# B and C rows of a state-space scan: from TensorE products and ScalarE copies to transfers out of a DRAM scratch

## The chip, the cores and the metric

The kernel runs on all 8 cores of one Trainium2 chip. Each core computes one quarter of the tokens of one of two batch entries; the recurrent parts run in full on each core, and no core waits for another. The metric is the time of the slowest core in device microseconds (us). Engines are called PE (TensorE), ACT (ScalarE), DVE (VectorE), POOL (GpSimd) and SP (SyncE, which only issues transfers here).

## What is computed

The model is an LSTM over 1024 tokens, then a Mamba block, hyperbolic attention with feed-forward, and a gated feed-forward. The change lies in the Mamba block, which is, cut to what matters:

```python
def _mamba_forward(x, norm_w, W_in, conv_w, conv_b, W_x, w_dt, b_dt, A_log, D_param, W_out):
    ...
    ssm_params = xc @ W_x
    dt_raw = ssm_params[..., 0:1]
    Bp = ssm_params[..., 1:1 + D_STATE]
    Cp = ssm_params[..., 1 + D_STATE:]
    dt = jax.nn.softplus(dt_raw * w_dt + b_dt)
    A_bar = jnp.exp(dt[..., None] * A)
    Bx = dt[..., None] * Bp[:, :, None, :] * xc[..., None]
    ...
    def step(h, inp):
        a, bx, c = inp
        h = a * h + bx
        y = jnp.sum(h * c[:, None, :], axis=-1)
        return (h, y)
    ...
    y = y + xc * D_param
    y = y * jax.nn.silu(z)
    return y @ W_out + residual
```

The inner width is 512 channels, with 16 states each.

## The kernel before

**Tiling.** Tokens lie along the free axis, in two chunks of L = 512. The 512 channels are CI = 4 tiles of 128 partitions (c = 0 to 3). The chunk's 16 states are walked one by one: a *row* r = 16 j + n is state n of chunk j, so there are ROWS = 32 rows of four tiles, and a *slot* is one tile of one row, n * 4 + c within a chunk. For a row and a tile the steps are:

- ACT, `decay(r, c)` (L1110): exp(dt * A) into one of the two PSUM banks ps_a.
- DVE, `u_times_b(r)` (L1318): bx = u * B for tiles 0 to 2 in one instruction, reading the B row from PSUM (ps_r). POOL makes tile 3 (L1186), from a copy of the row in SBUF, b3.
- DVE, `tensor_tensor_scan` (L1351): hh = ps_a * hh + bx along the tokens. It waits for the decay, for bx, and for POOL to be done with the row before the last (hh has two rows).
- POOL (L1205): hc = hh * C, with the C row in SBUF, cb (three slots).
- PE (L997): adds hc to the bank ps_y[c] by an identity product, over the 16 states.

**Where the rows come from.** B and C of a chunk are 32 rows of one bank (`bc_bank`). DVE splits them into three bf16 parts (L1250 to L1261). PE then makes each row on all 128 partitions by a product with a selector, `b_row(r)` (L905) and `c_row(r)` (L915). Both write the same bank ps_r, so they take turns: `c_row(r)` waits until DVE has read B row r and ACT has copied it, `b_row(r + 2)` waits until ACT has copied C row r + 1. ACT makes both copies, `b_row` (L1102) and `c_row` (L1117).

**Order.** Each engine runs a list written out in the code, in the loop over r and c. ACT at c = 3: decay(r, 3), decay(r + 1, 0), then the copy of B row r + 1, which waits for bx(r + 1), then the front work of that slot; at c = 1 the copy of C row r follows the decay. DVE: at c = 2 of each row, behind its scan, bx of the next row. POOL: hc of tiles 0, 1, 2, then bx of the next row's tile 3, then hc of tile 3. PE: `b_row(r + 2)` at c = 3, `c_row(r + 1)` behind the product at c = 1; in row 16 `c_row(17)` comes first, ahead of `skip` (L924), the product that opens each bank for the new chunk and waits for DVE's `gate` on the old one.

**Other work in the same loop.** During chunk 0 the front of chunk 1 (projection, convolution, dt, u) is woven in by slot numbers, such as XC (DVE, xc, L1241), EXP and LN (ACT, L1076 and L1081, with a table load at L1058 in row 14), U (DVE, uu, L1277). During chunk 1 the output projection of chunk 0 is woven in: PE's `project` makes a token tile in three thirds, at slots PROJ, PROJ + 1 and PROJ + 2 (L937, L942), and DVE adds it at slot ADD (L1309):

```python
    GATE, PROJ, ADD = (1, 1, 2, 3), (8, 13, 18, 23), (12, 17, 22, 27)
```

SP has nothing to do in the block but two loads for a later stage, w_qkv and b_kv (`early`, L834), at its start.

## Time and profile before

| | |
|---|---|
| median of 3 runs | 713.72 us (713.49 to 714.7) |
| profiled execution, its own time | 717.43 us |
| its span on the slowest core (5) | 715.6 us |
| spans of all cores | 704.6 to 715.6 us |
| first to last scan on core 5 | 260.8 to 513.9 us; 253 us, as on the other cores, which start it 2.4 to 10.1 us earlier |
| busy in the whole span | PE 571.2, DVE 525.4, ACT 429.0, POOL 276.8 us |

How to read it. The whole-span shares mix stages: LSTM to about 230 us, the Mamba block from there to 529 us, attention and the feed-forwards after it. The change can act only in the Mamba block, so the views are asked for that stretch. In a row of the timeline the bracket at the end is how long the engine had been idle before, and what ended that. A wait is put down to what came last by the profile.

### The profile page before, as it was taken

The numbers are of one execution on the slowest core, as the hardware profiler recorded it, in microseconds if no ns is written. First come the engines' busy times: TensorE is split into PE (matmuls) and PEld (weight loads), VectorE is DVE, ScalarE is ACT, GpSimd is POOL, SyncE is SP. The second block draws the span as 40 slices with busy tenths as digits, with TensorE's granted clock in tenths as the row PEclk, the third lists the DMA queues.
The fourth block names the chain that finished last, engine by engine and source line by source line (L and its number), as shares of the span: only waits on it lengthen the run. The fifth ranks groups of instructions, "written<-read, shape, count | busy, mean of one in ns | idle before, by whom it ended". The sixth has DMA issues, their size and how long they took to land. (4 is left out here: it accounts for less than half of the span.)

```text
span 715.6 us, 17314 instructions; the slowest of 8 cores (704.6 to 715.6 us)
## 1 busy us (share of the span) xinstructions
PE 571.2 (80%) x6336; PEld 349.9 (49%) x6336; DVE 525.4 (73%) x1079; ACT 429.0 (60%) x1205; POOL 276.8 (39%) x295
## 2 busy tenths in 40 slices
PE   5988889999995987798666587888787489345896
PEld 2466579999993332243221234322263332234685
DVE  2748877666772679999998978999977876655422
ACT  2467777666883384575576444566535688553772
POOL 0200001111110129888687677899735300000332
PEclk9866588888997999999898799999999579859898
DMA  8430000000001000000000000000008950000000
GB/s 208 125 134 17 3 4 4 6 4 4 5 5 63 1 0 0 1 0 1 0 1 0 0 0 1 0 1 0 1 11 243 351 207 1 2 1 0 1 1 16
DMA packets 13102, 25.58 MB, mean 36 GB/s; under 512 B 3152, under 2 KB 7888, under 8 KB 12880
## 3 DMA queue, kind: packets, MB, share of 16 engines
q1 hardware_dynamic: 13008, 24.37, 10.8%
q8 instruction: 53, 0.87, 0.5%
q14 instruction: 41, 0.34, 0.2%
HBM read 24.11 MB, written 0.26 MB: 34 GB/s over the span
## 5 line engine op out<-in xcount | busy, mean ns | idle before, releaser
L1205 POOL TENSOR_TENSOR hc<-hh,cb 128x512 f32<-128x512 f32 x126 | 164.2, 1326 | 43.5 <-DVE hh L1351 37.4
L997 PE MATMUL ps_y<-hc,ident 128*128 128x512 f32 x256 | 139.7, 641 | 9.9 <-POOL hc L1205 7.7
L1110 ACT ACTIVATE ps_a<-dt,a_neg 128x512 f32<-128x512 f32 x128 | 88.5, 691 | 57.1 <-DVE hh L1351 55.1
L494 POOL TENSOR_TENSOR hf<-og,tc 128x62 f32<-128x62 f32 (+2 forms) x66 | 21.0, 319 | 163.7 <-ACT tc L478 114.4
L1351 DVE TENSOR_TENSOR_SCAN hh<-ps_a,bx 128x512 f32<-128x512 f32 x64 | 75.9, 1210 | 8.9 <-ACT ps_a L1110 6.7
L997 PEld LDWEIGHTS ps_y<-hc,ident 128*128 128x128 f32 x256 | 46.6, 199 | 66.8 <-POOL hc L1205 49.5
L1351 DVE TENSOR_TENSOR_SCAN hh<-ps_a,state,bx 128x512 f32<-128x512 f32 x64 | 77.6, 1263 | 0.2 <-DVE bx L1318 0.2
L1318 DVE TENSOR_TENSOR bx<-uu,ps_r 128x1536 f32<-128x1536 f32 x31 | 53.7, 1732 | 4.0 <-PE ps_r L905 4.0
L1186 POOL TENSOR_TENSOR bx<-uu,b 128x512 f32<-128x512 f32 x31 | 39.3, 1269 | 28.0 <-ACT b L1102 27.5
L392 PE MATMUL ps_o<-h,wq 128*128 128x32 f16 (+3 forms) x1216 | 48.6, 178 | 0.0
L507 DVE TENSOR_REDUCE pre<-ps_if 128x124 f32<-128x248 f32 (+1 forms) x64 | 27.1, 423 | 27.4 <-PE ps_if L425 27.3
L392 PE MATMUL ps_g<-h,wq 128*128 128x32 f16 (+1 forms) x1024 | 45.8, 177 | 0.0
L1102 ACT ACTIVATE b<-ps_r 128x512 f32<-128x512 f32 x31 | 18.5, 597 | 43.7 <-DVE bx L1318 43.7
L425 PE MATMUL ps_if<-h,wq 128*128 128x64 f16 (+1 forms) x1024 | 42.6, 197 | 0.0
L392 PEld LDWEIGHTS ps_o<-h,wq 128*128 128x128 f16 x1216 | 40.2, 98 | 0.1
L478 ACT ACTIVATE tc<-gates 128x60 f32<-128x60 f32 (+3 forms) x112 | 28.6, 255 | 19.1 <-DVE gates L547 13.1
L392 PEld LDWEIGHTS ps_g<-h,wq 128*128 128x128 f16 x1024 | 36.3, 97 | 0.0
L542 DVE SCALAR_TENSOR_TENSOR prod<-gates 128x120 f32<-128x120 f32 (+3 forms) x112 | 32.4, 289 | 5.1 <-ACT gates L452 4.7
L425 PEld LDWEIGHTS ps_if<-h,wq 128*128 128x128 f16 x1024 | 35.9, 100 | 0.1
L915 PE MATMUL ps_r<-bc_parts,sel 128*128 128x512 bf16 x32 | 12.5, 390 | 28.4 <-ACT b L1102 28.1
L2112 ACT ACTIVATE pt<-ps_s 128x1024 f32<-128x1024 f32 x32 | 29.5, 1156 | 1.4 <-PE ps_s L2088 1.4
L515 DVE TENSOR_TENSOR h<-ps_o,tc 128x60 f16<-128x60 f32 (+3 forms) x112 | 24.4, 218 | 7.3 <-ACT tc L478 2.6
(452 smaller groups left out, 1399.5 us busy)
## 6 DMA issues: line engine op xcount, KB each, us to landing
g_h<-in_h1T SPq DMA_DIRECT2D x1, 4096.0 KB, 26.5
g_h<-in_h2T SPq DMA_DIRECT2D x1, 4096.0 KB, 36.2
w_f<-in_w_f SPq DMA_DIRECT2D x2, 1024.0 KB, 10.7
w_ada<-in_w_ada SPq DMA_DIRECT2D x1, 1536.0 KB, 7.6
wh<-in_Wh SPq DMA_DIRECT2D x1, 1024.0 KB, 10.5
w_in<-in_w_in SPq DMA_DIRECT2D x1, 1024.0 KB, 7.9
x<-in_x SPq DMA_DIRECT2D x1, 1024.0 KB, 10.0
sel<-in_sel SPq DMA_DIRECT2D x1, 1024.0 KB, 9.8
```

The lines of the kernel that those rows point to most:

```text
L392: last = nc.tensor.matmul(out[:, q, own], wq[:, w, k, col:col + P], h16[:, u, k, v, seg], start=False, stop=k == KD - 1 and last_term, ski ...
L425: last = nc.tensor.matmul(exact[g][:, :, q, own], wq[:, w, k, q * P:(q + 1) * P], h16[:, u, k, :, seg], start=False, stop=k == KD - 1 and ...
L478: nc.scalar.activation(tc[:, :, seg], gates[:, 1 - u, 3, :, seg], ACT.Tanh, scale=0.5).then_inc(X["tc"], 1)
L507: V.tensor_reduce(pre[:, :, seg], exact[g][:, :, :, own].rearrange("p h q s -> p q s h"), AX.X, ALU.add).then_inc(X["pre_if"], 1)
L542: V.scalar_tensor_tensor(prod[:, :, :, seg], gates[:, u, 0:2, :, seg], 1.0, gates[:, u, 2:4, :, seg], ALU.add, ALU.mult).then_inc(X["prods ...
L997: nc.tensor.matmul(ps_y[:, c, :], ident[:, :], hc[:, c, :], start=False, stop=n == DS - 1, skip_group_check=True).then_inc(S["y"], 1)
L1110: nc.scalar.activation(ps_a[:, i % 2, :], dt[:, j, c, :], ACT.Exp, scale=a_neg[:, c, n:n + 1]).then_inc(S["ab"], 1)
L1186: nc.gpsimd.tensor_tensor(bx[:, r % 2, CI - 1, :], uu[:, j, CI - 1, :], b3[:, r % 2, :], ALU.mult).then_inc(S["bx3"], 1)
L1205: nc.gpsimd.tensor_tensor(hc[:, c, :], hh[:, r % 2, c, :], cb[:, r % 3, :], ALU.mult).then_inc(S["hc"], 1)
L1318: nc.vector.tensor_tensor(bx[:, r % 2, 0:CI - 1, :], uu[:, j, 0:CI - 1, :], ps_r[:, :].unsqueeze(1).broadcast_to([P, CI - 1, L]), ALU.mult ...
L1351: nc.vector.tensor_tensor_scan(hh[:, r % 2, c, :], ps_a[:, i % 2, :], bx[:, r % 2, c, :], state[:, n, c:c + 1] if j else 0.0, ALU.mult, AL ...
L2112: nc.scalar.activation(pt[:, n % 3, :, :], ps_s[:, n % 3, :, :], ACT.Exp, scale=0.25 / (QSC * QSC)).then_inc(S["e"], 1)
```

## The change

B and C are no longer spread by PE for everyone. ACT copies the 32 rows of a chunk from the bank to SBUF once (`take_rows`), SP stores them to a DRAM tensor `rows`, and then SP reads each row back with a broadcast to 128 partitions: the C row into cb, the B row into b3 for POOL's tile. DVE's three tiles still read B from ps_r, so PE's `b_row` stays, while `c_row` and both of ACT's copies go. `b_row(r)` now waits for bx(r - 1) alone. SP issues one C row for each r, and one B row for each r but 0; each waits until POOL has freed the slot. The store of chunk 0 stands ahead of `early`, that of chunk 1 behind row 13. PE's product for dt of chunk 1, which overwrites the bank with B and C, waits for ACT's copy. The selector tensor is half as large.

```diff
+    RING = 3
+    ROWS_AT = SPLIT[1][2]
+    STORE_AT = 13
...
+        bc = s.sb("bc", [2 * DS, NCH, L])
...
+        def wait_c(engine, r):
+
+            engine.wait_ge(c_landed[r % RING], 16 * (r // RING + 1))
+
+        def wait_b(engine, r):
+
+            engine.wait_ge(b_landed[r % 2], 16 * (r // 2 + r % 2))
...
                 sems.clear_last(sp)
+                def store(j):
+
+                    sp.wait_ge(S["rows"], j + 1)
+                    sp.dma_start(rows[j], bc[:, j, :]).then_inc(S["stored"], 16)
+
+                store(0)
                 for dst, src, landed in early:
                     sp.dma_start(dst, src).then_inc(landed, 16)
+                for r in range(ROWS):
+                    j, n = r // DS, r % DS
+                    if n == 0:
+                        sp.wait_ge(S["stored"], 16 * (j + 1))
+                    if r >= RING:
+                        sp.wait_ge(S["hc"], (r - RING + 1) * CI)
+                    sp.dma_start(cb[:, r % RING, :], rows[j, DS + n:DS + n + 1, :].broadcast_to([P, L])).then_inc(c_landed[r % RING], 16)
+                    if r:
+                        if r > 2:
+                            sp.wait_ge(S["bx3"], r - 2)
+                        sp.dma_start(b3[:, r % 2, :], rows[j, n:n + 1, :].broadcast_to([P, L])).then_inc(b_landed[r % 2], 16)
+                    if r == STORE_AT:
+                        store(1)
...
                         pe.wait_ge(S["split"], j * 5 + (3 if j else 1))
+                        if j:
+                            pe.wait_ge(S["rows"], 2)
...
                 def b_row(r):
 
                     pe.wait_ge(S["split"], (r // DS + 1) * 5)
-                    pe.wait_ge(S["c_in"], max(r, 1))
-                    if r == 1:
-                        pe.wait_ge(S["bx"], bx_done(0))
+                    if r:
+                        pe.wait_ge(S["bx"], bx_done(r - 1))
+                    else:
+                        pe.wait_ge(S["rows"], 1)
...
-                def c_row(r):
-
-                    if r:
-                        pe.wait_ge(S["bx"], bx_done(r))
-                        pe.wait_ge(S["b_in"], r)
-                    else:
-                        pe.wait_ge(S["split"], 5)
-                    nc.tensor.matmul(ps_r[:, :], sel[:, DS + r % DS, :], parts[:, r // DS, :], start=True,
-                                     stop=True).then_inc(S["c_row"], 1)
...
-                def b_row(r):
-                    if r >= 3:
-                        act.wait_ge(S["bx3"], r - 2)
-                    act.wait_ge(S["b_row"], r + 1)
-                    act.wait_ge(S["bx"], bx_done(r))
-                    nc.scalar.activation(b3[:, r % 2, :], ps_r[:, :], ACT.Copy).then_inc(S["b_in"], 1)
...
-                def c_row(r):
-                    if r >= 3:
-                        act.wait_ge(S["hc"], (r - 2) * CI)
-                    act.wait_ge(S["c_row"], r + 1)
-                    nc.scalar.activation(cb[:, r % 3, :], ps_r[:, :], ACT.Copy).then_inc(S["c_in"], 1)
+                def take_rows(j):
+
+                    act.wait_ge(S["split"], j * 5 + 3)
+                    nc.scalar.activation(bc[:, j, :], bc_bank(j)[0:2 * DS, :], ACT.Copy).then_inc(S["rows"], 1)
...
                             decay(r + 1, 0)
-                            b_row(r + 1)
-                        if c == 1 and r:
-                            c_row(r)
+                        if r * CI + c == ROWS_AT:
+                            take_rows(1)
...
-                    pool.wait_ge(S["b_in"], r)
+                    wait_b(pool, r)
...
-                    pool.wait_ge(S["c_in"], r + 1)
+                    wait_c(pool, r)
```

Two places where the order matters. The first is PE at the start of row 16, the first of chunk 1, before the change: the C row of row 17 (L915), four skip products with three of the four hc products between them, and the B row of row 18 (L905).

```order
L915 MATMUL ps_r<-bc_parts,sel 128x512 [waits m_b_in,m_bx]
L924 MATMUL ps_y<-xc,par_d 128x512 [waits m_yz]
L997 MATMUL ps_y<-hc,ident 128x512 [waits m_hc]
L924 MATMUL ps_y<-xc,par_d 128x512 [waits m_yz]
L997 MATMUL ps_y<-hc,ident 128x512 [waits m_hc]
L924 MATMUL ps_y<-xc,par_d 128x512 [waits m_yz]
L997 MATMUL ps_y<-hc,ident 128x512 [waits m_hc]
L924 MATMUL ps_y<-xc,par_d 128x512 [waits m_yz]
L905 MATMUL ps_r<-bc_parts,sel 128x512 [waits m_c_in,m_split]
```

And after it, with the B row of row 17 and the last hc product of row 15 on top (L940 is the B row, L1019 hc, L949 skip):

```order
L940 MATMUL ps_r<-bc_parts,sel 128x512 [waits m_bx,m_split]
L1019 MATMUL ps_y<-hc,ident 128x512 [waits m_hc]
L949 MATMUL ps_y<-xc,par_d 128x512 [waits m_yz]
L1019 MATMUL ps_y<-hc,ident 128x512 [waits m_hc]
L949 MATMUL ps_y<-xc,par_d 128x512 [waits m_yz]
L1019 MATMUL ps_y<-hc,ident 128x512 [waits m_hc]
L949 MATMUL ps_y<-xc,par_d 128x512 [waits m_yz]
L1019 MATMUL ps_y<-hc,ident 128x512 [waits m_hc]
L949 MATMUL ps_y<-xc,par_d 128x512 [waits m_yz]
L940 MATMUL ps_r<-bc_parts,sel 128x512 [waits m_bx,m_split]
```

Between the last hc product of the old chunk and the skips nothing is left; both B rows wait for bx alone.

The second place is ACT from the end of row 13 to the third tile of row 14, before: the B copy of row 14 (L1102), three exponentials of the front (L1076), the decay of tile 1, the C copy (L1117), the table load, a logarithm, the decay of tile 2.

```order
L1102 ACTIVATE b<-ps_r 128x512 [waits m_bx,m_b_row,m_bx3]
L1076 ACTIVATE dt<-dt 128x512 [waits m_abs] x3
L1110 ACTIVATE ps_a<-dt,a_neg 128x512 [waits m_scan,m_dt]
L1117 ACTIVATE cb<-ps_r 128x512 [waits m_c_row,m_hc]
L1058 ACT_TABLE_LOAD
L1081 ACTIVATE dt<-dt 128x512 [waits m_exp]
L1110 ACTIVATE ps_a<-dt,a_neg 128x512 [waits m_scan,m_dt]
```

And after it, beginning with the decays of row 13's last and row 14's first tile:

```order
L1123 ACTIVATE ps_a<-dt,a_neg 128x512 [waits m_scan,m_dt] x2
L1096 ACTIVATE dt<-dt 128x512 [waits m_abs] x3
L1123 ACTIVATE ps_a<-dt,a_neg 128x512 [waits m_scan,m_dt]
L1078 ACT_TABLE_LOAD
L1101 ACTIVATE dt<-dt 128x512 [waits m_exp]
L1123 ACTIVATE ps_a<-dt,a_neg 128x512 [waits m_scan,m_dt]
```

The B copy ahead of the exponentials and the C copy ahead of the table load are gone, and with the first of them the wait for bx.

## Rows read from the trace of the kernel before

**Rows 1.** View by stretches, core 5: busy us, granted TensorE clock, DMA.

```profile
core 5: us, PE busy (x) PEld busy (x) DVE busy (x) ACT busy (x) POOL busy (x), PEclk, DMA share, GB/s
...
255.00:515.00 260.00, 201.37 (x458) 76.77 (x456) 239.00 (x207) 155.68 (x262) 206.98 (x161) 0.94 0.00 1
```

**Rows 2.** Waits of DVE, 255 to 530 us: total us, times, longest.

```profile
DVE hh L1351 <- ACT ps_a L1110: 6.7, 8, 2.1
DVE x L1309 <- PE ps_f L942: 5.8, 4, 2.0
DVE bx L1318 <- PE ps_r L905: 4.0, 2, 3.4
...
DVE hh L1351 <- POOL hc L1205: 1.8, 1, 1.8
```

**Rows 3.** Groups by line, 255 to 518 us: count, busy us, mean ns, idle before.

```profile
L1205 POOL TENSOR_TENSOR hc<-hh,cb 128x512 f32<-128x512 f32 x126 | 164.2, 1326 | 43.5 <-DVE hh L1351 37.4 <-ACT cb L1117 3.9 <-PE ps_y L997 0.9
...
L1351 DVE TENSOR_TENSOR_SCAN hh<-ps_a,state,bx 128x512 f32<-128x512 f32 x64 | 77.6, 1263 | 0.2 <-DVE bx L1318 0.2
...
L1318 DVE TENSOR_TENSOR bx<-uu,ps_r 128x1536 f32<-128x1536 f32 x31 | 53.7, 1732 | 4.0 <-PE ps_r L905 4.0
...
L1277 DVE TENSOR_TENSOR uu<-dt,xc 128x512 f32<-128x512 f32 x6 | 8.2, 1367 | 0.1
...
L1241 DVE SCALAR_TENSOR_TENSOR xc<-th,cv 128x512 f32<-128x512 f32 x4 | 5.8, 1441 | 0.0
```

**Rows 4.** Timeline of DVE: start, duration, instruction, idle before and releaser.

```profile
298.72 2.34 DVE L1351 TENSOR_TENSOR_SCAN hh<-ps_a,bx 128x512 f32<-128x512 f32 x2 [1.51 <-ACT ps_a L1110]
...
374.16 2.33 DVE L1351 TENSOR_TENSOR_SCAN hh<-ps_a,bx 128x512 f32<-128x512 f32 x2
377.13 1.22 DVE L1351 TENSOR_TENSOR_SCAN hh<-ps_a,bx 128x512 f32<-128x512 f32 x1 [0.63 <-ACT ps_a L1110]
380.16 1.22 DVE L1351 TENSOR_TENSOR_SCAN hh<-ps_a,bx 128x512 f32<-128x512 f32 x1 [1.81 <-POOL hc L1205]
...
384.68 1.72 DVE L1277 TENSOR_TENSOR uu<-dt,xc 128x512 f32<-128x512 f32 x1
...
395.95 0.66 DVE L1277 TENSOR_TENSOR uu<-dt,xc 128x512 f32<-128x512 f32 x1
...
406.77 0.66 DVE L1302 SCALAR_TENSOR_TENSOR z<-ps_y,z 128x512 f32<-128x512 f32 x1
...
414.42 1.75 DVE L1318 TENSOR_TENSOR bx<-uu,ps_r 128x1536 f32<-128x1536 f32 x1 [3.44 <-PE ps_r L905]
...
436.35 0.42 DVE L1309 TENSOR_TENSOR x<-x,ps_f 128x256 f32<-128x256 f32 x1 [1.98 <-PE ps_f L942]
...
447.42 0.42 DVE L1309 TENSOR_TENSOR x<-x,ps_f 128x256 f32<-128x256 f32 x1 [1.44 <-PE ps_f L942]
```

**Rows 5.** Timeline of ACT: C copy of row 0, B copy of row 14, table load.

```profile
254.80 0.59 ACT L1117 ACTIVATE cb<-ps_r 128x512 f32<-128x512 f32 x1
...
374.36 0.60 ACT L1102 ACTIVATE b<-ps_r 128x512 f32<-128x512 f32 x1 [0.97 <-DVE bx L1318]
...
377.62 1.28 ACT L1058 ACT_TABLE_LOAD   x1
```

**Rows 6.** Timeline of PE: C row 17, an hc product, a projection third.

```profile
405.92 0.38 PE L915 MATMUL ps_r<-bc_parts,sel 128*128 128x512 bf16 x1 [2.64 <-ACT b L1102]
...
424.47 1.02 PE L997 MATMUL ps_y<-hc,ident 128*128 128x512 f32 x2
425.32 1.03 PE L942 MATMUL ps_f<-w_out,z 128*128 128x256 f32 x4
```

**Rows 7.** Timeline of POOL: the first hc product, and bx of row 15.

```profile
262.20 1.56 POOL L1205 TENSOR_TENSOR hc<-hh,cb 128x512 f32<-128x512 f32 x1 [26.85 <-DVE hh L1351]
...
384.57 1.28 POOL L1186 TENSOR_TENSOR bx<-uu,b 128x512 f32<-128x512 f32 x1 [1.48 <-ACT b L1102]
```

**Rows 8.** DMA issues: KB each, us from issue to landing.

```profile
b_kv<-in_b_qkv SPq DMA_DIRECT2D x1, 256.0 KB, 4.9
...
out_dram<-g_y SPq DMA_DIRECT2D x2, 128.0 KB, 1.7
```

More of the change, by code:

```diff
@@ L719, in diagonal, with mamba @@
     return nc.scalar.activation(par_d[:, c, :], ident[:, :], ACT.Copy, scale=d_par[:, c:c + 1])
-def mamba(nc, sems, hist, x1, ident, W, v, ada, early, sel_landed):
+def mamba(nc, sems, hist, x1, ident, W, v, ada, early, sel_landed, rows):
     L = BANK
@@ L785, in mamba @@
         ps_y = s.ps("ps_y", [P, CI, L])
-        names = "z_act u_pool b_in bx3 pad tap sq ms ln rstd xn xproj xp conv cv cth xc bc split dtp v abs exp soft dt u zp z_in zth z2 " \
-                "b_row c_row c_in ab bx scan kept hc hc_v y yz out x1"
+        names = "z_act u_pool bx3 pad tap sq ms ln rstd xn xproj xp conv cv cth xc bc split dtp v abs exp soft dt u zp z_in zth z2 " \
+                "b_row rows stored ab bx scan kept hc hc_v y yz out x1"
         S = {n: s.sem("m_" + n) for n in names.split()}
+        c_landed, b_landed = ([s.sem(f"m_{n}_landed{i}") for i in range(ring)] for n, ring in (("c", RING), ("b", 2)))
         first = Modulate(nc, s, "na_", x1[:, 0:TL, :], v[:, 0:TL, :], ada, 0)
@@ L974, in _ @@
                 z(0, ZP[0])
-                c_row(0)
                 z(0, ZP[1])
@@ L985, in _ @@
                     j, n = r // DS, r % DS
-                    if n == 0 and j:
-                        c_row(r + 1)
                     for c in range(CI):
@@ L998, in _ @@
                                          skip_group_check=True).then_inc(S["y"], 1)
-                        if c == 1 and r + 1 < ROWS and not (n == 0 and j):
-                            c_row(r + 1)
                         if j + 1 < NCH:
@@ L2865, in build @@
             mamba(nc, sems, hist[:, :, :, :].rearrange("p k s l -> p k (s l)"), x1, ident,
-                  list(weights.values()) + [w_bc, conv_d, conv_h, par_d, sel], v_first, ada, early, sel_landed)
+                  list(weights.values()) + [w_bc, conv_d, conv_h, par_d, sel], v_first, ada, early, sel_landed, nc.dram_tensor("rows", (T // BANK, 2 * DS, BANK), F32).ap())
         tail(nc, sems, A, ident, own, ada, x1, v_first, r, w_qkv, b_kv, qkv_landed, out)
@@ L2881, in gates @@
         return np.concatenate([w[..., 0:2 * D], w[..., 3 * D:4 * D], w[..., 2 * D:3 * D]], axis=-1)
-    picks = np.zeros((P, 2 * DS), np.float32)
-    for n in range(2 * DS):
+    picks = np.zeros((P, DS), np.float32)
+    for n in range(DS):
         picks[[n, 64 + n, 96 + n], n] = 1.0
```

14 lines of the change are left out of this document (7 added, 7 removed).

## The prediction, as it was made before the run

> **What bounds the kernel now.** The view of all cores comes first: their spans run from 704.6 to 715.6 us, and from the first to the last scan it takes 253 us on every one (table above), so the slowest core can stand for all. The view by stretches then says who is full where the change is made: between 255 and 515 us DVE works for 239 of 260 us, against 201 for PE, 156 for ACT and 207 for POOL [rows 1]. The groups by line say what a state row costs DVE at least: four scans of 1.26 us and one product bx of 1.73 us, in sequence [rows 3]. Each overlaps the end of the one before by some 0.08 us in the timeline, so a row of the second chunk takes about 4 x 1.18 + 1.65 = 6.4 us. POOL has five products, 1.28 us long where nothing holds them [rows 7], with the same overlap 1.24 us apart: 6.2 us. So DVE is the bound, POOL is close behind, and what the change can give back is DVE's idle time. The view of waits lists it [rows 2]: 6.7 us for the decay of ACT, 5.8 us for the output projection, 4.0 us for a B row, 1.8 us put down to POOL. The work that is removed, 63 copies of 0.60 us on ACT [rows 5] and 32 products of 0.38 us on PE [rows 6], is not by itself on the path. It matters only where it, or the wait in front of it, stands before something that DVE waits for.
>
> **The decays, 3.9 us of the 6.7.** ACT's B copy of row r+1 waits until DVE has made bx(r+1), and front work queued behind it starts only then. The longest of the eight waits, 2.1 us, is in the opening and has no B copy ahead of it; it stays. At 298.72 DVE waits 1.51 us [rows 4]: in front of that decay ACT had a B copy, an xp copy, a table load and a tanh. Without the wait for bx the same three start some 1.5 us earlier and end before the scan that the decay itself waits for; 1.45 us return. Of the remaining 3.1 us, 0.63 (at 377.13) belongs to the next place. The other 2.5 us are five waits of 0.2 to 0.8 us of the same pattern, each smaller than the 0.60 us copy plus ACT's wait for bx in front of it, and I take them all.
>
> **The table load of row 14.** ACT has a B copy at 374.36, three exponentials, a decay, the C copy, a table load at 377.62 (1.28 us), a logarithm and the next decay [rows 5]. DVE waits 0.63 us at 377.13 and 1.81 us at 380.16 [rows 4]; the trace names POOL for the second, but POOL's product was long done, and what ended last is that decay. In the new order the exponentials need not wait for bx and are over before the scan that the decay waits for, which ended at 375.3 (the first of the two at 374.16) [rows 4]. The decay then ends near 376.0 and, with no C copy behind it, the table load starts there in place of 377.62. All that follows it is 1.6 us earlier, so the scan of 380.16 starts at 378.6: 1.5 us back of 2.44, because the table load is still there.
>
> **The chunk boundary, 3.4 us.** DVE idles 3.44 us before bx of row 18 at 414.42 [rows 4]. PE stood at the C row of row 17 until 405.92, because that product shares the bank with B and waits for bx(17) and for ACT's copy [rows 6]; seven products of skip and hc are queued behind it, and B row 18 behind them. New: PE goes to the skip products as soon as DVE's gates allow. The last gate ended at 407.4 [rows 4], the skip behind it takes about 0.9 us and the B product 0.38, so B row 18 is there by about 408.9, against 411 when DVE asks. All 3.44 us go. The first such wait (4.0 minus 3.4, 0.5 us, at row 2 [rows 2]) goes as well.
>
> **The output projection, 5.8 us in four waits** [rows 2]. An add at slot 12, 17, 22 or 27 waits for the projection's last third at slot 10, 15, 20 or 25, which stands behind PE's product of hc for that slot, which stands behind POOL. I walk it with POOL caught up. T is the end of the scan with c=2; the scans then end at T+2.8 (c=3, after bx), T+4.0, T+5.2, T+6.3; POOL's products end at T+1.4, T+4.1, T+5.3, T+6.6. PE's product pairs and thirds start 0.85 us apart [rows 6]. First add (slot 12): the thirds end at T+3.9, DVE arrives at T+4.0, no wait. Second: end T+6.1, DVE at T+5.2, wait 0.9 in place of 1.98 [rows 4]. Third: end T+7.8, DVE at T+6.3, wait 1.4 as now (1.44). Fourth: none, since bx lies between. Of 5.8 us 2.3 stay; gain 3.4 us. What is late next in the second and third is POOL's own product, which no one speeds up.
>
> **The end, 0.3 us.** PE's last products come somewhat earlier, since POOL's last one is done before DVE's; the chain of projections behind them is PE's own and stays.
>
> **The port between DVE and POOL, 3 us, bound -3 to +5.** DVE's product uu with both inputs in SBUF took 1.72 us at 384.68 and 0.66 us at 395.95 [rows 4]. At 384.57 POOL had begun a bx product of 1.28 us [rows 7], held until then by the B copy; DVE's ended 0.55 us after it. The four xc products have a mean of 1.44 us and the six uu of 1.37 us [rows 3]; against 0.66 that is 3.1 and 4.2 us of excess. The Trainium skill, SBUF — State Buffer, section on the read and write ports, says that such an instruction and a GpSimd one that reads SBUF exclude each other, whoever starts first; by that rule, with which these rows agree, the order of starts decides. In the new kernel POOL has no B copy to wait for and runs directly behind the scans. A two-input operation that follows a scan then often meets an idle POOL. At 384.68 that gives 1.06 us, at the four xc products about 0.5 us each. I take 3 us; nothing excludes that the meetings get worse, and I allow 3 us for that.
>
> **What is added.** SP issues 65 transfers. In the opening ACT's copy of the 32 rows of B and C takes the place of the C copy at 254.80, 0.59 us [rows 5]. The store should land like the output's, 1.7 us after issue [rows 8], so at about 257.3. The first C row queues behind w_qkv and b_kv, which the change moves behind this store; b_kv, of the same shape (one row of 2 KB to 128 partitions), landed in 4.9 us behind 768 KB [rows 8]. That gives 261.4 for b_kv, and near 262 to 262.6 for C row 0. POOL asks at 262.20 [rows 7]. POOL idles over a microsecond between its first products, so up to 264 costs nothing. Bounds: 0 and, if a load takes twice the 4.9 us from its own issue, 3 us. I take 0. By the skill's DMA: Bandwidth & Descriptors (the cost of one transfer), 2.0 us plus bytes over 436 GB/s, a row would land in an estimated 2.6 us; the sum would be the same.
> In the steady state C row r is issued when POOL ends row r-3, two rows (12.5 us) before use, and B row r with it, about 10 us before use; 4.9 us fits twice. The second store, at row 13, and ACT's copy for it (0.6 us at slot 39, where ACT waits for DVE anyway) are hidden. Whether a steady stream slows compute no row shows; I allow 2 us. PE's dtp now waits for ACT's copy, before slot 43 needs it.
>
> **The sum.** 1.45 + 2.5 + 1.5 + 3.44 + 0.5 + 3.4 + 0.3 = 13.1 us from waits, and 3 from the port: 16.1, taken as 16. The profiled execution took 717.4 us with a span of 715.6, which is 3.7 above the median of 713.7. By its own time the changed kernel comes to 701.4; against the median, **697.7 us**.
>
> **Rivals.**
> 1. *The port gives nothing or takes.* Then 13.1 to 10.1 us: 700.6 to 703.6. For it: phases shift with each wait removed, and at 395.95 the product met no one already. Chance 0.2.
> 2. *POOL or PE becomes the bound.* POOL's margin is 0.2 us a row at 1.24 us; the mean product of 1.33 us [rows 3] makes it 6.6 us. If that held in the 16 rows of the second chunk, 16 x 0.2 = 3 us and the projection's 3.4 us would go: 705 to 708; with PE, dense between 300 and 330 us, up to 712. Against it: the long products stand where DVE holds the port. Chance 0.1.
> 3. *Slower: the transfers are not there in time.* A B row goes out at the end of row r-3 and is used near the end of row r-1; POOL's cycle of two rows is landing + 0.9 us of issues + two products, so it decides from a landing of 12.8 - 3.4 = 9.4 us on. At 12 us each row takes 1.3 us more, 29 rows 38 us, less 16: 736. For it: eight cores each read one 2 KB line 128 times over, without pause. Against: 4.9 us behind 768 KB. Chance 0.05.
> 4. *Nothing moves*, because the DVE waits found are replaced by the next engine's throughout: 712.3 to 715.1. The walks above speak against it. Chance 0.04.
> 5. *More than forecast*: nearly all of DVE's waits go, and 5 us at the port: below 694. Chance 0.09.
>
> The forecast itself, 694 to 700.6, has 0.5, and 0.02 is left for losses under rival 3's price. The range 693.5 to 706 leaves out most of rivals 3 to 5 and a part of 2, together about 0.2. What a measurement here can tell from no change is about 0.2%, 1.4 us. Faster: 0.5 + 0.2 + 0.1 + 0.09 = 0.89, rounded to 0.9; within 0.2%: 0.04; slower: 0.06.
>
> **What would show it.** The distance from first to last scan should fall from 253 us to about 238. DVE's wait for a B row should be gone, its wait for the decay be near 3 us (opening and row 14), and for the projection 2 to 3 us in two waits. POOL should wait for scans alone, and no longer before bx. The xc and uu products should have a mean below 1.2 us. A POOL wait on a landed row in the middle, or landings above 9 us, would prove rival 3; DVE waits on POOL's hc in the second chunk rival 2.

## The result, and the profile after

The changed kernel takes **697.43 us** (median of 4 runs, 695.84 to 714.31); the kernel before took 713.61 us (713.12 to 714.7) beside it. The ratio is 0.9764 (95% interval 0.9732 to 0.9795), a gain of 16 us by the medians. 697.7 was forecast. The 714.31 is a run in which one half of the chip ran slower; the median has it in, and the ratio, which leaves it out, stands for 696.8 us, a gain of 16.8.

The profiled execution took 695.84 us with a span of 694.1, against 717.4 and 715.6 before. From the first to the last scan the eight cores took 252.4 to 253.2 us before and take 234.1 to 237.3 us now, 235.5 on average: **17.4 us** less. The two slowest cores have 253.1 and 234.1 us, 19.0 less. Of the other 2.5 us of the span's fall, 3.8 are that the slowest core of before came to its first scan at 260.8 and that of now at 257.0 us, within the scatter of both kernels (250.7 to 260.8, and 252.9 to 257.0); behind the last scan it took 1.3 us longer.

By stretches, the slowest core now (core 2), beside [rows 1]. Columns as there:

```profile
core 2: us, PE busy (x) PEld busy (x) DVE busy (x) ACT busy (x) POOL busy (x), PEclk, DMA share, GB/s
250.00:500.00 250.00, 203.68 (x464) 79.56 (x463) 242.50 (x230) 127.11 (x208) 206.81 (x161) 0.94 0.40 71
```

DVE is busy for 242.5 of 250 us, where it was 239 of 260. The transfers are new: 0.40 of the DMA engines, 71 GB/s. ACT has lost some 30 us of work (149.9 to 119.3 us from the first to the last scan, on these two cores).

The waits of DVE in the stage (total us, times, longest), which answer to [rows 2]:

```profile
DVE hh L1362 <- ACT ps_a L1123: 3.3, 2, 2.2
...
DVE x L1320 <- PE ps_f L967: 1.1, 1, 1.1
DVE bx L1302 <- POOL uu L1202: 0.5, 1, 0.5
```

Of 18.3 us in the four kinds of wait of [rows 2], 4.4 are left: 13.9 us came from waits. No wait for a B row and none for POOL's hc remains. The same places in DVE's timeline, beside [rows 4]:

```profile
366.93 1.22 DVE L1362 TENSOR_TENSOR_SCAN hh<-ps_a,bx 128x512 f32<-128x512 f32 x1 [1.11 <-ACT ps_a L1123]
...
371.45 0.66 DVE L1288 TENSOR_TENSOR uu<-dt,xc 128x512 f32<-128x512 f32 x1
...
396.60 1.72 DVE L1329 TENSOR_TENSOR bx<-uu,ps_r 128x1536 f32<-128x1536 f32 x1
...
416.25 0.42 DVE L1320 TENSOR_TENSOR x<-x,ps_f 128x256 f32<-128x256 f32 x1 [1.08 <-PE ps_f L967]
...
424.15 1.73 DVE L1329 TENSOR_TENSOR bx<-uu,ps_r 128x1536 f32<-128x1536 f32 x1
425.85 0.42 DVE L1320 TENSOR_TENSOR x<-x,ps_f 128x256 f32<-128x256 f32 x1
```

At the table load of row 14 1.11 us are left of 2.44. The uu product that took 1.72 us takes 0.66. At 396.60, bx of row 18, there is no idle time where there were 3.44 us. Of the projection's waits only the second stands, 1.08 us; at the third add (425.85) DVE arrives straight from a bx product and waits for nothing.

The groups by line, beside [rows 3] (count, busy us, mean ns, idle before):

```profile
L1216 POOL TENSOR_TENSOR hc<-hh,cb 128x512 f32<-128x512 f32 x126 | 164.2, 1328 | 52.8 <-DMA cb<-rows 28.1 <-DVE hh L1362 19.2 <-issue 4.0
...
L1362 DVE TENSOR_TENSOR_SCAN hh<-ps_a,state,bx 128x512 f32<-128x512 f32 x64 | 77.6, 1262 | 0.2 <-DVE bx L1329 0.2
...
L1288 DVE TENSOR_TENSOR uu<-dt,xc 128x512 f32<-128x512 f32 x6 | 6.2, 1033 | 0.1
L1252 DVE SCALAR_TENSOR_TENSOR xc<-th,cv 128x512 f32<-128x512 f32 x4 | 3.9, 976 | 0.0
```

The uu products lost 2.0 us (8.2 to 6.2), the xc products 1.9 (5.8 to 3.9); hc and the scans of the second chunk are as long as before. POOL waits for scans, and for a landed row only once, at its first product. The landings (KB each, median us from issue):

```profile
cb<-rows SPq DMA_DIRECT2D x32, 256.0 KB, 4.5
b<-rows SPq DMA_DIRECT2D x31, 256.0 KB, 5.8
rows<-bc SPq DMA_DIRECT2D x2, 64.0 KB, 3.7
```

**The opening was not free.** On core 6 the C row was issued at 249.79 and POOL's first product began at 257.76, though its scan had ended near 254.68:

```profile
257.76 1.27 POOL L1216 TENSOR_TENSOR hc<-hh,cb 128x512 f32<-128x512 f32 x1 [29.93 <-DMA cb<-rows]
258.99 1.71 POOL L1202 TENSOR_TENSOR uu<-dt,xc 128x512 f32<-128x512 f32 x1
```

DVE then waited 1.16 us for that uu:

```profile
260.73 0.69 DVE L1302 TENSOR_TENSOR bx<-uu,ps_r 128x512 f32<-128x512 f32 x1 [1.16 <-POOL uu L1202]
```

Cores 1 and 4 show the same (2.6 and 2.7 us late). On cores 2, 3, 5 and 7 the row was 0.7 to 1.9 us late and DVE did not wait; on core 0 it was in time. From issue to landing it took 4.7 us on core 0 and up to 7.9 on core 6.

**One instruction grew on three cores.** DVE's first step of a convolution, with one input in SBUF, takes 0.53 to 0.55 us on every core of before. Of after, core 0, and behind it what POOL did at that time:

```profile
274.62 2.98 DVE L1238 TENSOR_SCALAR cv<-xp,conv_h 128x512 f32<-128x512 f32 x1
```

```profile
272.35 1.29 POOL L1197 TENSOR_TENSOR bx<-uu,b 128x512 f32<-128x512 f32 x1
273.57 3.74 POOL L1216 TENSOR_TENSOR hc<-hh,cb 128x512 f32<-128x512 f32 x3
```

and core 3, with POOL's products at that time:

```profile
275.83 0.52 DVE L1238 TENSOR_SCALAR cv<-xp,conv_h 128x512 f32<-128x512 f32 x1
```

```profile
274.81 4.45 POOL L1216 TENSOR_TENSOR hc<-hh,cb 128x512 f32<-128x512 f32 x3
```

On core 0 POOL ran hc products without a gap until 277.3, and DVE's instruction ended at 277.6. On core 3 POOL ran them without a gap as well, and DVE's instruction began at the same point of a running product (1.02 us behind its start, on core 0 1.05), yet took 0.52 us. In both it ended 0.29 us behind the end of a product of POOL: on core 3 of the one that ran, on core 0 of the third. So it can let one or two more products go ahead of it, and what decides that no run here shows. It took 2.97 to 2.98 us on cores 0, 4 and 6, which are the three with the longest stage (236.6 to 237.3 us against 234.1 to 234.9). It was 1.09 on core 5 and 0.52 on the others. The five cores on which it did not grow to 2.98 us have 234.6 us on average, and "without the long cv product" below means these.

### The profile page after: what moved, and what is told of

It is laid out like the page before. It is cut to its first block and busy times, and to the rows that moved or that the text cites. A ratio compares the mean times of both kernels' runs of the same rounds, so it can differ in the third digit from the quotient of the medians.

```text
span 694.1 us, 17169 instructions; the slowest of 8 cores (689.8 to 694.1 us)
## 1 busy us (share of the span) xinstructions
PE 559.4 (81%) x6304; PEld 342.4 (49%) x6304; DVE 520.6 (75%) x1079; ACT 398.3 (57%) x1144; POOL 276.7 (40%) x295
## 5 line engine op out<-in xcount | busy, mean ns | idle before, releaser
L1019 PE MATMUL ps_y<-hc,ident 128*128 128x512 f32 x256 | 141.4, 654 | 34.6 <-POOL hc L1216 31.4
L1019 PEld LDWEIGHTS ps_y<-hc,ident 128*128 128x128 f32 x256 | 45.1, 199 | 115.1 <-POOL hc L1216 97.9
L1362 DVE TENSOR_TENSOR_SCAN hh<-ps_a,bx 128x512 f32<-128x512 f32 x64 | 74.9, 1204 | 3.6 <-ACT ps_a L1123 3.3
L425 PE MATMUL ps_if<-h,wq 128*128 128x64 f16 (+1 forms) x1024 | 40.7, 193 | 0.2 <-issue 0.2
L425 PEld LDWEIGHTS ps_if<-h,wq 128*128 128x128 f16 x1024 | 34.2, 98 | 0.5 <-issue 0.3
L392 PE MATMUL ps_if<-h,wq 128*128 128x32 f16 (+2 forms) x576 | 23.5, 184 | 7.2 <-DVE h L515 6.3
L392 PEld LDWEIGHTS ps_if<-h,wq 128*128 128x128 f16 x576 | 19.8, 102 | 18.8 <-DVE h L515 18.6
```

The lines of the kernel that those rows point to most:

```text
L392: last = nc.tensor.matmul(out[:, q, own], wq[:, w, k, col:col + P], h16[:, u, k, v, seg], start=False, stop=k == KD - 1 and last_term, ski ...
L425: last = nc.tensor.matmul(exact[g][:, :, q, own], wq[:, w, k, q * P:(q + 1) * P], h16[:, u, k, :, seg], start=False, stop=k == KD - 1 and ...
L1019: nc.tensor.matmul(ps_y[:, c, :], ident[:, :], hc[:, c, :], start=False, stop=n == DS - 1, skip_group_check=True).then_inc(S["y"], 1)
L1362: nc.vector.tensor_tensor_scan(hh[:, r % 2, c, :], ps_a[:, i % 2, :], bx[:, r % 2, c, :], state[:, n, c:c + 1] if j else 0.0, ALU.mult, AL ...
```

## The experiments

They ran on four other chips, where the kernel before took 713 to 743 us. On these, TensorE's granted clock in the middle of the first chunk (40 to 80 us behind the first scan) is 0.96 to 1.00 on some cores and 0.81 on others (one core of the second "C rows only" has 0.79 and stands with the latter, another has 0.91 and 249.5 us and is left out), and the stage's length goes with it. So this table, from first to last scan in us, is split by it and is what the readings below rest on. It does not level the cv product, which took 2.98 us on three of the four full-clock cores of "after again". In "B rows only", "idle copies", "three rows" and "more traffic" the 32 rows of B and C are kept in an unused part of z2 in place of a tile of their own.

| kernel | cores near 1.0 | cores at 0.81 | median us | ratio to before, 95% |
|---|---|---|---|---|
| before | 252.4 to 253.2 (8 cores) | - | 713.61 | 1 |
| after | 234.1 to 237.3 (8) | - | 697.43 | 0.9764 (0.9732 to 0.9795) |
| after again | 234.7 to 237.4 (4) | 238.8 to 240.2 (4) | 717.23 | 0.9789 (0.9686 to 0.9892) |
| C rows only | 251.3 (2) | 249.7 to 255.0 (6) | 717.51 | 0.9954 (0.9906 to 1.0002) |
| C rows only, again | 250.9 to 251.9 (5) | 252.7 (2) | 727.13 | 0.9904 (0.9813 to 0.9995) |
| B rows only | 241.2 (4) | 244.9 to 245.8 (4) | 716.75 | 0.9919 (0.9863 to 0.9974) |
| POOL waits for bx | 235.2 to 236.2 (4) | 239.3 to 240.3 (4) | 710.32 | 0.9819 (0.9728 to 0.9911) |
| idle copies | - | 240.2 to 242.0 (8) | 706.4 | 0.9767 (0.9691 to 0.9842) |
| idle copies, again | 235.2 to 236.1 (4) | 239.9 to 241.8 (4) | 717.23 | 0.972 (0.9611 to 0.9828) |
| loads behind | 234.5 to 234.6 (4) | 238.8 to 238.9 (4) | 699.61 | 0.9724 (0.9683 to 0.9765) |
| B one row later | - | 238.4 to 240.9 (8) | 702.05 | 0.976 (0.9704 to 0.9815) |
| three rows | 234.7 to 237.6 (4) | 238.6 to 240.7 (4) | 706.54 | - |
| tuned | 233.5 to 233.6 (2) | 237.7 to 239.2 (6) | 699.41 | 0.9715 (0.9677 to 0.9753) |

### One part alone: C rows, B rows

**C rows only.** B goes back to a copy on ACT:

```diff
-                        sp.dma_start(b3[:, r % 2, :], rows[j, n:n + 1, :].broadcast_to([P, L])).then_inc(b_landed[r % 2], 16)
...
+                def b_row(r):
+                    if r >= 3:
+                        act.wait_ge(S["bx3"], r - 2)
+                    act.wait_ge(S["b_row"], r + 1)
+                    act.wait_ge(S["bx"], bx_done(r))
+                    nc.scalar.activation(b3[:, r % 2, :], ps_r[:, :], ACT.Copy).then_inc(S["b_in"], 1)
```

> Only the C rows come by transfer; ACT copies the B rows out of PSUM for POOL again, behind the wait for bx, and PE's B row waits for that copy. Theory (the waits gave the time, each at its own place): PE's places are repaired, ACT's and POOL's are not. DVE's waits for a B row (4.0 us before) and most of that for the projection (5.8 before) go, the waits for the decay stay near 8 us with the one put down to POOL, and the xc products keep a mean above 1.3 us because POOL still stands at the B copy. That gives 713.6 - 4.0 - 4.7 = 705 us. Rival (the work taken off ACT and PE gave the time): half of the copies and all the products are gone, so 704 us, but with every wait smaller by about its share, the decay waits near 5 us.

Once more, beside the changed kernel:

> Only the C rows come by transfer; B for GpSimd's tile is again a product on TensorE and a copy on ScalarE that waits for bx. The run of this edit so far lay on a chip with many cores at a low clock. Theory (the wait in front of ScalarE's B copy is the costly part, C the smaller one): 4 to 8 us of first to last scan above the changed kernel's once both are read at the same clock minus what C gives alone, that is 245 to 250 us on cores near full clock, and a time of 708 to 712 us. Rival (C part and B part are worth about the same, the first look was disturbed): 243 us or below, time 704 to 706 us.

The boundary wait for the B row is gone, as expected, but the stage fell by some 1.6 us only (251.3 against 252.9), and the ratios of 0.9954 and 0.9904 miss the 705 us and the 708 to 712 us that were expected (they stand for 710.3 and 706.8; the interval of the second ratio takes in its theory and its rival). Waits of DVE and of POOL, core 4 of the first run:

```profile
DVE hh L1368 <- ACT ps_a L1128: 9.1, 10, 2.2
DVE x L1326 <- PE ps_f L965: 7.2, 3, 2.7
```

```profile
POOL bx L1203 <- ACT b L1120: 21.6, 22, 1.6
```

Half of the 4.0 us of the B row was given back: decays 9.1 us in place of 6.7 and 1.8 put down to POOL, projection 7.2 in place of 5.8. POOL still stands 22 times in front of ACT's copy, which stands in front of DVE's bx, so its hc are late, PE's products behind them and the adds behind these. The expected 4.7 us of the projection did not come on these cores: I had booked it to C, and it hangs in part on B. The second run has the same waits (9.1 us for decays, 7.4 for the projection, on core 5).

It hangs on the clock too. Here are the second chunks of core 4 and of core 1 of the first run, columns as above:

```profile
390.00:504.50 114.50, 90.89 (x205) 37.85 (x209) 105.75 (x91) 56.45 (x86) 95.39 (x78) 0.92 0.11 33
```

```profile
396.30:506.50 110.20, 86.97 (x209) 34.90 (x209) 105.69 (x91) 56.60 (x86) 95.29 (x78) 0.97 0.10 34
```

DVE has the same work, and the waits for the projection are 7.2 us on core 4 and 4.1 on core 1. The four cores of both runs with a mean clock of 0.97 in that chunk took 110.1 to 111.4 us for it, the others 113 to 115 at 0.92 to 0.94; the kernel before took 114.6 to 114.7 at 0.97. But those four had a low clock in the first chunk, so the column "cores near 1.0" shows "C rows only" with a second chunk at 0.92, where every other kernel of the table has 0.94 to 0.98. An estimate for C alone without the dip is 136.8 us, the mean of its first chunks near 1.0, and 110.1 to 111.4, together 247 to 248 us: 5 to 6 us less than before, in place of 1.6. That lies within the theory's 245 to 250 and above the rival's 243. No core had both chunks at such a clock, and why it dipped was not tried.

**B rows only.** C goes back to PE and ACT, in the places of before:

```diff
-                    sp.dma_start(cb[:, r % RING, :], rows[j, DS + n:DS + n + 1, :].broadcast_to([P, L])).then_inc(c_landed[r % RING], 16)
...
+                def c_row(r):
+                    if r >= 3:
+                        act.wait_ge(S["hc"], (r - 2) * CI)
+                    act.wait_ge(S["c_row"], r + 1)
+                    nc.scalar.activation(cb[:, r % 3, :], ps_r[:, :], ACT.Copy).then_inc(S["c_in"], 1)
```

> Only POOL's B rows come by transfer; C rows are made by PE and copied by ACT as before the change. (The 32 rows are kept in a part of z2 that is not used yet, for want of room.) Theory: the decay waits fall to 4 us (opening, table load with a C copy still ahead of it), the xc products fall to a mean of 1.0 us, POOL no longer waits before bx; PE still stands at C row 17 until bx(17), so DVE waits some 2.7 us at row 18, and the projection waits stay above 3 us. 713.6 - 4.6 - 3.7 - 1.5 = 704 us. If the two halves add up, this gain and that of the C-only kernel give together the 16.8 us of the full change; a rival that needs both at once (one bank shared by two rows as the only cause) has both halves near 713.

Core 2:

```profile
DVE hh L1381 <- ACT ps_a L1133: 3.5, 3, 1.6
DVE bx L1348 <- PE ps_r L935: 3.5, 2, 2.7
...
DVE x L1339 <- PE ps_f L972: 2.4, 3, 1.2
```

The stage falls by 11.7 us (252.9 to 241.2); the ratio, 0.9919, stands for 707.8 us where 704 was expected, with half of the cores at 0.81. The waits for decays are at 3.5 us, the projection's at 2.4, and the B row at the boundary keeps 2.7 us, as C row 17 and ACT's copy still stand in front of it. So B alone gives 11.7 and both 17.4 us, and with B done C gives 5.7 (241.2 to 235.5). C alone gave 1.6 us as measured, and 5 to 6 by the estimate above: it is not shown that part of the gain is had only together.

### Was it the copies or the waits in front of them?

ACT makes 62 copies of 0.6 us again, one fewer than before the change (the expectation says 63), which nobody waits for:

```diff
+                def copied(before):
+
+                    act.wait_ge(S["idled"], before)
+                    nc.scalar.activation(idle[:, :], hs[0][:, 0, :], ACT.Copy).then_inc(S["idled"], 1)
...
+                            copied(2 * r)
+                        if c == 1 and r:
+                            copied(2 * r - 1)
```

> The changed kernel with 63 copies of 128x512 put back on ACT, at the places of the old ones, but out of a tile that is always ready into one that nobody reads, so they wait for nobody. (The 32 rows are kept in a part of z2, for want of room.) Theory (the wait for bx was the price, not the copy): some 1 us more, from the table load of row 14 (0.6 us) and one or two crowded decays, 697 to 698.5; no wait for a B row and none at row 18. Rival (work): ACT's share of the gain is given back, 702 or more.

Every core of that profile was at 0.81, so it ran once more, beside the changed kernel:

> ScalarE does 63 copies of 0.6 us again, in the places of the old ones, but they wait for nothing of VectorE and nobody waits for them. The run of this edit so far was read from a disturbed profile. Theory (the waits in front of the copies were the cost, not the copies): first to last scan at most 1 us above the changed kernel's at the same clock. Rival (the copies' own time on ScalarE counts): 5 us or more above it, with VectorE's waits for decays back at 5 to 6 us in place of 3.

> The changed kernel as it is, beside the other three on one chip, so that they are compared with it and not with a run of another chip. Both theories: first to last scan 234 to 235.5 us on cores whose TensorE clock is near 1.0 in the first chunk, 238 to 241 us on cores at 0.81; median 696 to 702 us, 2 to 2.7% under the kernel before on the same chip.

Near full clock it took 235.2 to 236.1 against 234.7 to 237.4 us on the same chip, ratios 0.972 and 0.9789. But the cv product took 0.52 us on all four of these cores, and 2.98 on three of the four of the changed kernel. Against the cores without the long cv product (234.7 here, 234.6 on average in the first profile) the copies cost some 1 us, as the theory had it, and DVE's waits for decays are 4.3 to 4.4 us in place of 3.3. At 0.81 they cost 1.6 us on average (241.1 against 239.5), part of which is the cv product again (2.0 against 1.2 us on average). So of the 17.4 us the 38 us of ACT work are worth about one, far below the rival's 5. The rest is the waits in front of the copies, and PE's 32 C products of 0.38 us with the bank that they shared; no run puts these products back alone, so what their work is worth is not shown.

### The port

POOL's bx waits for DVE's bx of the row, as ACT's copy made it wait before; nothing else is changed:

```diff
                     wait_b(pool, r)
+                    pool.wait_ge(S["bx"], bx_done(r))
```

> The changed kernel with one wait more: POOL starts its bx product only when DVE's bx of the same row is done, so some 0.4 us later in each row; POOL still has slack. Port theory (where DVE's two-input products meet POOL's decides some 3.7 us): the means of xc and uu rise again towards 1.2 to 1.4 us, and the time by 1 to 3 us, to 698 to 700. Rival (the shorter xc and uu are a by-product that costs nothing): no change, 696.8 within 0.5.

Core 2 of this run:

```profile
POOL bx L1198 <- DVE bx L1330: 10.4, 19, 1.2
```

```profile
L1289 DVE TENSOR_TENSOR uu<-dt,xc 128x512 f32<-128x512 f32 x5 | 6.8, 1364 | 0.0
L1253 DVE SCALAR_TENSOR_TENSOR xc<-th,cv 128x512 f32<-128x512 f32 x4 | 5.0, 1258 | 0.0
```

and of "loads behind" (below), which lacks that wait:

```profile
L1289 DVE TENSOR_TENSOR uu<-dt,xc 128x512 f32<-128x512 f32 x5 | 6.5, 1293 | 0.0
L1253 DVE SCALAR_TENSOR_TENSOR xc<-th,cv 128x512 f32<-128x512 f32 x4 | 3.9, 980 | 0.0
```

The xc products have a mean of 1.26 us in place of 0.98 when only POOL's phase is moved, 1.1 us for the four, so their length is a matter of phase. The uu products do not settle it. The two lines have five records of the six; cores with all six have 6.6 to 7.5 us here, 7.2 in "loads behind" and 6.2 to 7.2 in the changed kernel. The stage is longer than in "loads behind" by 0.5 us in the first chunk (128.2 against 127.8) and 0.6 in the second (107.4 against 106.8), and 235.65 us on average are 1.0 more than in the changed kernel without the long cv product. That is the low end of the 1 to 3 us expected. Against all its cores (235.5 on average) it is no loss, as here the cv product took 0.66 us on all four cores near full clock. So about 1 us of the port's gain is shown by an edit; the rest is read from the lengths of the instructions.

### How much slack the transfers have

**Loads behind.** w_qkv and b_kv are issued at row 3, behind the first rows:

```diff
-                for dst, src, landed in early:
-                    sp.dma_start(dst, src).then_inc(landed, 16)
                 for r in range(ROWS):
...
+                    if r == RING:
+                        for dst, src, landed in early:
+                            sp.dma_start(dst, src).then_inc(landed, 16)
```

> The changed kernel, but the two loads of 1 MB for the later stage are issued behind the first five row transfers instead of ahead of them. In the changed kernel C row 0 landed up to 3.1 us after POOL could have used it, and on three cores DVE then waited 1.2 us for POOL's uu. Theory (it queues behind that 1 MB): C row 0 lands within 4 us of its issue, POOL waits for the scan alone, the 1.2 us go on all cores; the time falls by 0 to 1.2 us, 696.3. Rival (the landing is slow because it is the first read of freshly stored rows): C row 0 still lands 7 us or more after issue, no change.

POOL's first product now waits for its scan alone, the four cores near full clock agree within 0.1 us (234.5 to 234.6), and the 1.2 us wait for POOL's uu is gone from all. C row 0 landed 3.1 to 4.5 us after its issue, where it had been 4.7 to 7.9, so it was the loads ahead of it that had held it. Against 235.5 the stage is 0.9 us shorter. But the cv product took 0.52 us on these four and 1.10 on the others, and against the cores without the long cv product (234.6 us) nothing is left: the wait of 1.2 us had been on three cores only, and the six uu products take 7.2 us here in place of 6.2. Whether the moved loads or chance kept the cv product short no run shows.

**B one row later.** Each B row is issued a row later, which halves its lead:

```diff
-                        if r > 2:
-                            sp.wait_ge(S["bx3"], r - 2)
+                        if r > 1:
+                            sp.wait_ge(S["bx3"], r - 1)
```

> The changed kernel, but a B row is issued only one row ahead of its use (it waits for POOL's bx of row r-1, not r-2), which shortens its lead from about 10 to about 5 us. Theory (a landing of 5.8 us is hidden only by the lead): from bx to bx POOL needs landing + 0.4 + 1.3 = 7.5 us, against 6.4 us of DVE in the rows of chunk 1, so POOL waits for a landed row in nearly every row, and the time rises by 1.1 x 15 = 16 us or more, to 713 and beyond. Rival (the landing time shown is not what POOL sees, the row is there after 3 us): no change, 697.

It cost nothing: 238.4 to 240.9 us, as the others at 0.81. Landings and POOL's waits on core 2:

```profile
cb<-rows SPq DMA_DIRECT2D x32, 256.0 KB, 4.6
b<-rows SPq DMA_DIRECT2D x31, 256.0 KB, 4.4
```

```profile
POOL hc L1216 <- DMA b<-rows: 1.9, 3, 1.0
```

My 16 us rested on a landing of 5.8 us. That is the landing of a B row that is issued right behind a C row; issued apart from it, it is 4.4 here, and 3.0 in "B rows only", where there is no C row. The sum itself holds with the right landing: in a row of 6.4 us POOL has 6.4 - 1.3 = 5.1 us between two bx products, in which it makes its four hc products while the row comes, and 0.4 + 4.4 = 4.8 us fit into that. By this estimate only 0.3 us are left.

**More traffic.** From row 3 on, two more copies of each B row go to a tile that nobody reads:

```diff
+                    for m in range(2 if r >= RING else 0):
+                        sp.wait_ge(S["idled"], 16 * (2 * (r - RING) + m))
+                        sp.dma_start(idle[:, :], rows[j, n:n + 1, :].broadcast_to([P, L])).then_inc(S["idled"], 16)
```

> From row 3 on two more copies of each B row are fetched to a tile that nobody reads, each after the one before has landed: twice the row traffic on every core, the work of the engines unchanged, SyncE's issues of the real rows a little later behind the idle ones. Theory (the transfers cost the engines nothing, and the rows have several us of slack): first to last scan within 1 us of the changed kernel's at the same clock. Rival (the stream of transfers slows compute or lengthens the landings until rows come late): 29 rows at 0.3 us or more each, 9 us or more, with GpSimd waits on landed rows in the middle of the stage.

788.6 us, ratio 1.0749 (1.0657 to 1.0841); the stage takes 284 to 326 us. Queue of SP, POOL, and landings on core 7:

```profile
SPq L867 <- DMA idle<-rows: 262.7, 57, 11.4
```

```profile
POOL bx L1201 <- DMA b<-rows: 112.1, 27, 6.1
```

```profile
idle<-rows SPq DMA_DIRECT2D x58, 256.0 KB, 4.8
cb<-rows SPq DMA_DIRECT2D x32, 256.0 KB, 6.0
b<-rows SPq DMA_DIRECT2D x31, 256.0 KB, 8.3
```

SP stood 57 times in front of the idle copies, two landings of 4.8 us one after the other in each row of 6.4, and the real rows were issued behind that. Its traffic was 97 to 115 GB/s in either chunk, about that of the next run, which costs nothing; so the edit tested SP's wait and not the stream. It shows what rival 3 looks like when it comes true: POOL waits for a landed B row 27 times. The last run parts the two, with one more copy a row, two tiles, and a wait for the copy two rows back:

```diff
+                    if r >= RING:
+                        i = r - RING
+                        if i >= 2:
+                            sp.wait_ge(idled[i % 2], 16 * (i // 2))
+                        sp.dma_start(idle[:, i % 2, :], rows[j, n:n + 1, :].broadcast_to([P, L])).then_inc(idled[i % 2], 16)
```

> From row 3 on one more copy of each B row is fetched to one of two tiles that nobody reads; SyncE waits only for the copy two rows back, 12 us or more earlier, so that it is not held as in the run before, where it waited for two landings in a row (that run does not tell the stream's cost from SyncE's wait). Traffic of the stage is half as much again. Theory (transfers cost the engines nothing, what cost 50 to 90 us in the run before was SyncE held by the idle copies' landings of 4.8 us): first to last scan within 1 us of the changed kernel's at the same clock (234 to 235.5 at a clock near 1.0 in the first chunk, 238 to 241 at 0.81), landings of B rows 6 to 9 us. Rival (the stream itself slows engines or brings rows late): 245 us or more on every core, and GpSimd waits on landed rows in most rows.

Core 4 of this run, by stretches and by landings:

```profile
260.00:490.00 230.00, 185.68 (x410) 69.95 (x409) 226.44 (x198) 114.38 (x184) 203.96 (x160) 0.94 0.64 103
```

```profile
cb<-rows SPq DMA_DIRECT2D x32, 256.0 KB, 3.8
b<-rows SPq DMA_DIRECT2D x31, 256.0 KB, 6.6
idle<-rows SPq DMA_DIRECT2D x29, 256.0 KB, 8.2
```

At 103 in place of 69 GB/s over the same stretch the stage is as it was (234.7 to 237.6 near full clock; the 237.6 is the one of the four with a long cv product, 2.15 us, and a wait of 1.2 us for POOL's uu). The stream itself costs the engines nothing, up to this rate, and even landings of 6.6 us come in time. Four rows without SP's wait were not tried.

### A kernel with the remaining waits moved

"Loads behind", and the logarithms of row 14 and the second add a slot or two later:

```diff
-    LN = (57, 59, 60, 60)
-    DT = (58, 60, 61, 62)
-    U = (59, 61, 62, 63)
+    LN = (59, 59, 60, 60)
+    DT = (60, 60, 61, 62)
+    U = (60, 61, 62, 63)
...
-    GATE, PROJ, ADD = (1, 1, 2, 3), (8, 13, 18, 23), (12, 17, 22, 27)
+    GATE, PROJ, ADD = (1, 1, 2, 3), (8, 13, 18, 23), (12, 18, 22, 27)
```

> The changed kernel with the three waits that are left addressed: the 1 MB of loads behind the first rows, the table load with the first logarithm at slot 59 (c = 3, behind which ACT has the time of bx) in place of 57, and the second projection add at slot 18 in place of 17, behind bx. Theory: DVE's wait of 1.1 us for the decay at row 14 and that of 1.1 us for the projection go, the opening as in the kernel with the loads behind: 694 us. Rival (what is freed there is lost to later meetings with POOL): 696 to 697.

The wait for decays falls from 3.3 to 2.2 us and the projection's is gone. The second chunk takes 105.6 in place of 106.8 us. The first takes 127.9 against 127.8 in "loads behind", so the wait at row 14 came back somewhere that I did not find. The stage is 1.0 us shorter than in "loads behind" and 1.9 shorter than in the changed kernel, or 1.1 if its cores with the long cv product are left out. It is the fastest of all by ratio, 0.9715, but its interval and those of "loads behind" and of the changed kernel overlap; only the stage tells them apart.

## Why the prediction was right, and where not

- **Decays, 1.45 + 2.5 + 1.5 = 5.45 us: right.** The waits in front of the scans fell from 6.7 and 1.8 to 3.3 us, by 5.2. What stays is as foreseen, the opening (2.2) and the table load (1.1). Only with B moved does it come: with C alone there are 9.1 us.
- **Boundary and first B row, 3.94 us: right**, 4.0 to 0. It hangs on C: with C alone it is gone on core 4, with B alone 2.7 of the 3.4 stay.
- **Projection, 3.4 us: too small, 4.7.** The step that failed is "Third: end T+7.8, DVE at T+6.3, wait 1.4 as now". Slot 22 has c = 2, and at c = 2 DVE makes the next row's bx ahead of the add, 1.7 us that the walk from T had counted for the fourth add and not for this one. The second wait was forecast at 0.9 and is 1.08.
- **The end, 0.3 us: not seen.** From the last scan to the end it takes 201.2 to 201.7 us before and 200.2 to 203.0 now.
- **The port, 3 us: right in kind, and its size differs by core.** xc and uu gave 3.9 us, and the scans of the first chunk 1.0 on core 2 (75.9 to 74.9), while dt and z grew by some 0.7: 4 to 5 us there. On cores 0, 4 and 6 the cv product took 2.45 of it back. Of all this the edit with POOL's wait shows about 1 us. The prediction weighed only meetings of products that were long before, and put what might get worse into a bound (-3), without a place. The Trainium skill, SBUF — State Buffer, section "SBUF: two separate sides", puts an instruction of VectorE in a two-port performance mode into the same class as one with two SBUF inputs; this tensor_scalar, with one tile as input, ended 0.29 us behind the end of a GpSimd product at 0.52 us as at 2.98, which agrees. By the same section the one that starts first has the ports; on core 0 two GpSimd products went ahead that had started behind it (274.80 and 276.03 against 274.62), and there the rows decide.
- **The opening, taken as 0: wrong on three cores.** "Near 262 to 262.6 for C row 0" against a need of 262.20 means at most 0.4 us late; it was 0.7 to 3.1 us late on seven cores, all but core 0. The slack of 1.8 us was right: up to 1.9 late cost nothing, 2.6 to 3.1 late cost DVE 1.2 us. What failed is the landing behind the 1 MB of loads, read from b_kv's 4.9 us: b_kv took 4.8 to 8.0 us and C row 0 4.7 to 7.9. "Loads behind" shows that the loads held it; why more on some cores than on others stays open. In the middle a row took 4.5 and 5.8 us, and 3.0 alone, where the prediction's side estimate was 2.6.
- **Rival 3 did not come, and its threshold was not tested.** "It decides from a landing of 9.4 us on": the medians in the changed kernel are 4.5 and 5.8 us. In "More traffic" POOL waited at a median landing of 8.3 us, but there the rows were issued late, behind SP's wait, which the threshold leaves out. The mechanism is real when SP is held (788.6 us).
- **Rival 2 did not come at full clock, but is near.** In "loads behind" core 0 and core 2 run the same code at two clocks; the 40 us that begin 40 us behind the first scan:

```profile
294.70:334.70 40.00, 39.91 (x79) 16.68 (x78) 35.91 (x32) 18.95 (x33) 33.62 (x27) 0.81 0.27 66
```

```profile
291.30:331.30 40.00, 34.88 (x80) 13.79 (x78) 39.84 (x36) 21.25 (x37) 34.52 (x27) 0.96 0.26 69
```

At 0.81 PE is full and DVE idles 4 us; at 0.96 it is the other way round. The first chunk takes 132.0 against 127.8 us.

So the sum fits the stage, 17.4 us on average and 19.0 on the slowest core of each profile, against 16 forecast. That the time came out within 0.3 us is in part luck. Projection and port gave 2 to 3 us more than booked, and the cv product took 2.45 back on cores 0, 4 and 6 and the opening 1.2 on cores 1, 4 and 6. The two profiles differ by 21.6 us, as the slowest core of before also came late to its first scan. And the 697.43 has the slower run in it; without that the time is 696.8 us, 0.9 below the forecast.

## What to carry to other kernels

A copy that waits is costly by what is queued behind its wait, not by its own time: 62 copies without waits cost about 1 us here near full clock, while the change that takes them away with their waits, and PE's products for C, gave 17.4 us. When the parts of a change do not add up, look at the clock of each stretch before you call it interplay: 11.7 and 1.6 us alone were 17.4 together, and by the estimate above most of the difference came from a second chunk at 0.92 in place of 0.97. And compare cores on which the same instruction took the same time: one product that grew by 2.45 us on some cores hid a loss of 1 us in two of these comparisons and showed a gain of 0.9 us in a third. And when DVE's waits go, look at each of its SBUF-to-SBUF instructions that now may start inside a run of POOL products, and at the first transfer of the stage, which queues behind all that is issued with it.

## What was not expected of the hardware

- A one-input tensor_scalar of DVE (128x512 fp32, SBUF to SBUF) takes 0.52 to 2.98 us while POOL's products follow each other. In the changed kernel it ended 0.3 us behind the end of one of them on all eight cores, and from the same start against POOL (0.23 to 0.25 us before the end of a product) it took 0.52 us on four cores and 2.98 on three.
- The granted clock of TensorE in the first chunk differs between cores of one run, 0.81 against 0.96 to 1.00. In "loads behind" that is worth 4.2 us of stage (132.0 against 127.8), with PE busy for 39.9 of 40 us at 0.81.
- A broadcast of one 2 KB row to 128 partitions landed in 3.0 us when it was issued alone, 4.4 to 5.8 in pairs, and 4.7 to 7.9 behind a megabyte in the opening; half as much traffic again did not slow any engine.
